# Sixteen late fused units of a 13x13 convolution block as three float32r products of halves, with a root and a raw load in another place

## The edit

The eight units of band 9 and the eight of band 10 (those done in stages 10 and 11 while the convolution still runs) are no longer one float32 matmul each. ScalarE writes a float32r high half of the unit, GpSimd the float32r remainder, VectorE splits the weights of image 1 once, and TensorE adds three float32r products: high by high, low weights by high rows, high weights by low rows. These units are taken two at a time behind a group. Room for four halves of each kind comes from laying `wab`, `vprod` and `lk_all` over buffers that are idle at that time; for that the second residual buffer is cleared and first loaded later. In stage 2 the root of the variance of image 0 is taken ahead of `split_high(3)`. In stage 4 the raw rows of stage 7 are asked for behind the first residual rows of that stage, and in stage 5 those of stage 8 at its head, where it was the other way round.

```diff
--- before.py
+++ after.py
@@ -21,6 +21,7 @@
 
 F32 = mybir.dt.float32
 F16 = mybir.dt.float16
+F32R = mybir.dt.float32r
 ALU = mybir.AluOpType
 ACT = mybir.ActivationFunctionType
 AX = mybir.AxisListType
@@ -87,6 +88,9 @@
 FUS_BANKS = 2
 
 
+HALVES = 4
+
+
 FUSE_STEP = (NQ, 0, NQ, 3 * NQ // 2, 3 * NQ // 2, NQ)
 FUSE_FIRST, FUSE_LATER = 5, 2
 
@@ -120,8 +124,20 @@
 
     k1 = NK if s < S - 1 else NK - 2
     for i in range(n):
-        after[k0 + i * (k1 - k0) // n].append(divmod(first + i, NQ))
+        step = 2 * (i // 2) if s >= S - 2 else i
+        after[k0 + step * (k1 - k0) // n].append(divmod(first + i, NQ))
     return after
+
+
+def split_units():
+
+    return [(s, k, unit) for s in range(S - 2, S) for k in range(NK) for unit in fusions(s)[k] if s == S - 1 or k > 3]
+
+
+def split_index(fs, at):
+
+    units = [unit for _, _, unit in split_units()]
+    return units.index((fs, at)) if (fs, at) in units else None
 
 
 def unit_at(s, n):
@@ -183,7 +199,6 @@
         wq_lo = sb("wq_lo", [128, 3, 128], F16)
         m_base = sb("m_base", [128, 2, 2, 256])
         wf = sb("wf", [128, 3, 4, 256])
-        wab = sb("wab", [128, 3, 2, 256])
 
 
         raw_1 = att_in[:, :, :].rearrange("p k n -> p (k n)")[:, 0:ZI * ZC].rearrange("p (i n) -> p i n", i=ZI)
@@ -195,12 +210,18 @@
         ab = sb("ab", [128, 2, NP])
         y = sb("y", [128, 2, NP, 2])
         rest = sb("rest", [128, 2, PIX])
+        spare = (rest[:, 1, :], att_in[:, :, :].rearrange("p k n -> p (k n)")[:, 0:PIX])
+        vprod = [v[:, 0:NTAP * NT].rearrange("p (n t) -> p n t", t=NT) for v in spare]
+        wab = [v.rearrange("p (e b n) -> p e b n", e=3, b=2) for v in spare]
         cst = sb("cst", [128, NCONST])
-        lk_all = sb("lk_all", [128, ATT * ATT * LK * LK // 128])
+        lk_all = y[:, :, :, :].rearrange("p q n e -> p (q n e)")[:, 0:ATT * ATT * LK * LK // 128]
         taps = sb("taps", [128, NTAP, NT], F16)
-        vprod = sb("vprod", [128, NTAP, NT])
         vtap = sb("vtap", [128, NTAP])
         wx = sb("wx", [128, B, 128])
+        x_hi = sb("x_hi", [128, HALVES, HALF], F32R)
+        x_lo = sb("x_lo", [128, HALVES, HALF], F32R)
+        wx_hi = sb("wx_hi", [128, 128], F32R)
+        wx_lo = sb("wx_lo", [128, 128], F32R)
         a_stats = sb("a_stats", [128, 2 * CHUNKS, 6])
         x_stats = sb("x_stats", [128, 3 * TILES, 6])
         a_st = sb("a_st", [128, 4])
@@ -320,6 +341,10 @@
         placed_rest = sem("placed_rest")
         fuse_done = sem("fuse_done")
         out_ready = sem("out_ready")
+        wx_high = sem("wx_high")
+        wx_low = sem("wx_low")
+        x_high = sem("x_high")
+        x_low = sem("x_low")
 
         block = ctx.enter_context(nc.Block())
 
@@ -410,6 +435,11 @@
 
         def fused(g):
             return fus[:, bank_of(g), 0:HALF] if bank_of(g) < FUS_BANKS else conv[:, 0, 0:HALF]
+
+        def unit_of(fs, at):
+
+            u = unit_at(fs, at)
+            return xr[:, load_of(TPS * fs + u // TA) % R, HALF * (u % TA):HALF * (u % TA) + HALF]
 
         def place_at(s, q, g):
 
@@ -493,13 +523,14 @@
                     sp.wait_ge(static_low, 5)
                 load_x(n)
             load_raw(sp, 4)
-            for i in range(2):
-                load_rest(i)
+            load_rest(0)
+            sp.wait_ge(mids_low, 3)
+            load_rest(1)
             for s in range(S):
                 if s == 2:
                     for k in range(3, CHUNKS):
                         load_chunk(sp, 1, k)
-                if 1 < s < S - 3 and s != T - 1:
+                if 1 < s < S - 3 and s != T - 2:
                     load_raw(sp, s + 3)
                 if s in (T - 1, T):
 
@@ -510,7 +541,7 @@
                 tiles = [TPS * fs + u // TA for fs, u in done]
                 for i in tiles:
                     store(i)
-                    if s == T - 1 and i == tiles[0]:
+                    if s == T - 2 and i == tiles[0]:
                         load_raw(sp, s + 3)
                 for i in tiles:
 
@@ -601,10 +632,10 @@
                         link(ins)
                 link(nc.gpsimd.tensor_tensor(wf[:, 0:3:2, 1:3, :], wf[:, 0:3:2, 1:3, :], m_base[:, :, :, :], ALU.add))
                 link(nc.gpsimd.tensor_tensor(wf[:, XS, 1:3, :], wf[:, XE, 1:3, :], wf[:, XO, 1:3, :], ALU.add), mids_ready)
-                link(nc.gpsimd.tensor_tensor(wab[:, :, :, :], wf[:, :, 0:4:2, :], wf[:, :, 1:4:2, :], ALU.add), mids_ready)
-
-
-            nc.gpsimd.memset(rest[0:XIDT, :, :], 0.0).then_inc(rest_cleared, 1)
+                link(nc.gpsimd.tensor_tensor(wab[b], wf[:, :, 0:4:2, :], wf[:, :, 1:4:2, :], ALU.add), mids_ready)
+
+
+            nc.gpsimd.memset(rest[0:XIDT, 0, :], 0.0).then_inc(rest_cleared, 1)
             nc.gpsimd.memset(zx[:, XS, :, :], 0.0).then_inc(z_cleared, 1)
             pool.wait_ge(mid_loaded, 32)
             nc.gpsimd.tensor_tensor(wf[:, XS, 0:4:3, :], wf[:, XE, 0:4:3, :], wf[:, XO, 0:4:3, :], ALU.add).then_inc(edge_sums, 1)
@@ -617,19 +648,30 @@
             pool.wait_ge(mids_ready, 1)
             pool.wait_ge(z_rest, 4)
             nc.gpsimd.tensor_tensor(eab, ef[:, :, 0:4:2, :], ef[:, :, 1:4:2, :], ALU.add).then_inc(edge_sums, 1)
-            link(nc.gpsimd.tensor_tensor(wab[:, :, :, :], wf[:, :, 0:4:2, :], wf[:, :, 1:4:2, :], ALU.add), mids_ready)
+            link(nc.gpsimd.tensor_tensor(wab[0], wf[:, :, 0:4:2, :], wf[:, :, 1:4:2, :], ALU.add), mids_ready)
             pool.wait_ge(pair_loaded, 16)
             nc.gpsimd.tensor_tensor(wq[:, JAB, :], wq[:, JA, :], wq[:, JB, :], ALU.add).then_inc(pair_sum, 1)
+            def units_low(units):
+                for fs, at in units:
+                    n = split_index(fs, at)
+                    pool.wait_ge(x_high, n + 1)
+                    nc.gpsimd.tensor_tensor(x_lo[:, n % HALVES, :], unit_of(fs, at), x_hi[:, n % HALVES, :], ALU.subtract).then_inc(x_low, 1)
+
+            split = [unit for _, _, unit in split_units()]
             for s in range(2, S):
                 differences(nc.gpsimd, pool, s)
                 split_low(nc.gpsimd, pool, s)
+                if s == 2:
+                    pool.wait_ge(mids_low, 3)
+                    nc.gpsimd.memset(rest[0:XIDT, 1, :], 0.0).then_inc(rest_cleared, 1)
                 if s == T - 1:
                     mids_of(1)
+            units_low(split)
 
         @block.scalar
         def _(act):
             act.dma_start(cst[:, 0:MIX], consts[:, 0:MIX]).then_inc(const_loaded, 16)
-            act.dma_start(lk_all[:, :], lkflat).then_inc(lk_loaded, 16)
+            act.dma_start(lk_all, lkflat).then_inc(lk_loaded, 16)
             load_raw(act, 0, (0,))
 
             def scaled(dst, src, done):
@@ -728,6 +770,14 @@
                         last = nc.scalar.activation(dst, src, ACT.Copy)
                 last.then_inc(placed, 1)
 
+            def unit_high(fs, at):
+
+                n = split_index(fs, at)
+                act.wait_ge(placed, 2 * fs + unit_at(fs, at) % 2 + 1)
+                if n >= HALVES:
+                    act.wait_ge(fuse_done, NQ * fs + at - HALVES + 1)
+                nc.scalar.activation(x_hi[:, n % HALVES, :], unit_of(fs, at), ACT.Copy).then_inc(x_high, 1)
+
             def mids_high_of(b, j):
 
                 act.wait_ge(mids_ready, 2 * b + (2 if j == JAB else 1))
@@ -735,7 +785,7 @@
 
                     act.wait_ge(conv_done, NK * (T - 1) + {JAB: 3, JA: 7, JB: 9}[j])
                 if j == JAB:
-                    scaled(w_hi[:, JAB, :, 0, :, :], wab[:, :, :, :], mids_high)
+                    scaled(w_hi[:, JAB, :, 0, :, :], wab[b], mids_high)
                 else:
                     tap_at = 1 if j == JA else 0
                     scaled(w_hi[:, j, :, 0, tap_at, :], wf[:, :, 2 if j == JA else 1, :], mids_high)
@@ -805,6 +855,10 @@
             pair_low(2)
             share_direct(1)
             odd_columns(3)
+            slots = [(s, k) for s in range(2, S) for k in range(NK)]
+            high_at = {}
+            for s, k, unit in split_units():
+                high_at.setdefault(slots[max(slots.index((s, k)) - 2, slots.index((unit[0] + 1, 0)))], []).append(unit)
             for s in range(2, S):
                 image, t = divmod(s, T)
                 after = fusions(s)
@@ -821,8 +875,8 @@
                         if late:
                             split_high(s + 1)
                         if s == 2:
+                            x_root_of(0)
                             split_high(3)
-                            x_root_of(0)
                             place(1, 0)
                             place(1, 1)
                     if s == T + 2 and k == 1:
@@ -846,6 +900,8 @@
                         place(s, 0)
                         if s == T - 1:
                             mids_high_of(1, JA)
+                    for unit in high_at.get((s, k), ()):
+                        unit_high(*unit)
             place(S - 1, 1)
             for odd in range(2):
```

(26 more changed lines are left out.)

## What the kernel has to compute

```python
# x: (16, 64, 192, 192) float32
def gn(v, G=32, eps=1e-5):
    g = v.reshape(B, G, C // G, H, W)
    m = jnp.mean(g, axis=(2, 3, 4), keepdims=True)
    s = jnp.var(g, axis=(2, 3, 4), keepdims=True)
    return ((g - m) / jnp.sqrt(s + eps)).reshape(v.shape)

def conv_block(x):
    F_att, F_idt = x[:, :16], x[:, 16:]
    pooled = F_att.mean(axis=(2, 3))
    h1 = gelu(pooled @ w1.T + b1)
    k = (h1 @ w2.T + b2).reshape(B, 16, 3, 3)
    out_dk = 0
    for i in range(3):
        for j in range(3):
            out_dk += xp[:, :, i:i + H, j:j + W] * k[:, :, i, j][:, :, None, None]
    out_lk = conv(F_att, lk_filter, padding=6)          # 16 x 16 x 13 x 13
    out = concatenate([out_lk + out_dk, F_idt], axis=1)
    return einsum('bchw,oc->bohw', out, fusion_w) + fusion_b

result = x + conv_block(gn(x))
```

## Where the time went without the edit

| | |
|---|---|
| time, median of 3 runs | 330.09 us (329.59 to 331.01) |
| profiled execution, its own time | 330.41 us |
| span of its slowest core | 328.6 us (eight cores: 324.3 to 328.6) |
| granted TensorE clock, mean by core | 0.989 to 0.997 of full speed |
| busy share of the span | PE 90%, PEld 73%, DVE 63%, ACT 59%, POOL 42% |
| chain that ended last, largest shares | PE conv L1282 44%, PE fus L1364 16%, DMA rest<-in_x 3% |
| DMA | 55.78 MB, mean 170 GB/s |

### Its profile

The page is one execution under the profiler, slowest core; times in us unless marked ns, Lnnn a source line. Parts: engine busy times, 40 slices in busy tenths (PEclk is TensorE's granted clock), DMA queues, the critical chain, the costliest instruction groups (busy, mean ns, idle before and its releaser), DMA issues.

```text
span 328.6 us, 6668 instructions; the slowest of 8 cores (324.3 to 328.6 us)
## 1 busy us (share of the span) xinstructions
PE 294.2 (90%) x2578; PEld 240.1 (73%) x2578; DVE 206.5 (63%) x410; ACT 193.8 (59%) x239; POOL 136.9 (42%) x87
## 2 busy tenths in 40 slices
PE   0136999999699999998999999999999999999992
PEld 0033555559687888986888988999888888888870
DVE  2889989999377376384388698332544543452472
ACT  1066857994797485952893885878854865050020
POOL 4031009855707417895509715555175174000000
PEclk9999999999899999999999999999999999999999
DMA  7999996795165894699599999793068553444456
GB/s 173 295 304 199 209 262 130 167 216 95 48 154 135 197 230 125 145 224 268 142 208 257 229 187 225 194 175 50 2 158 207 141 138 106 120 125 119 120 132 181
DMA packets 40816, 55.78 MB, mean 170 GB/s; under 512 B 4496, under 2 KB 38160, under 8 KB 40784
## 3 DMA queue, kind: packets, MB, share of 16 engines
q1 hardware_dynamic: 39536, 53.78, 70.6%
q10 hardware_dynamic: 1248, 1.57, 1.7%
HBM read 36.46 MB, written 18.87 MB: 168 GB/s over the span
## 4 chain that ended last, share of the span: by engine, by line
PE 62%; DVE 9%; ACT 7%; DMA 4%; issue 4%; POOL 3%; SPq 2%; ACTq 0%; DVEq 0%; POOLq 0%
PE conv L1282 44%; PE fus L1364 16%; DMA rest<-in_x 3%; DVE z_lo L1003 1%; ACT z_f L653 1%; DVE xr L1059 1%; DVE zx L998 1%; DMA out<-xr 1%; ACT xr L728 1%; DVE w_lo L937 1%; POOL wab L620 1%; POOL zd L545 1%; ACT z_hi L710 1%; SPq L348 1%; SPq L389 1%
## 5 line engine op out<-in xcount | busy, mean ns | idle before, releaser
L1282 PE MATMUL conv<-z_lo,w_hi 128*128 128x192 f16 (+1 forms) x660 | 163.7, 248 | 0.0
L1282 PE MATMUL conv<-z_hi,w_hi 128*128 128x192 f16 (+1 forms) x660 | 163.7, 248 | 0.0
L1282 PE MATMUL conv<-z_hi,w_lo 128*128 128x192 f16 (+1 forms) x660 | 163.7, 248 | 0.0
L728 ACT ACTIVATE xr<-y 32x384 f32<-32x384 f32 x92 | 50.7, 551 | 66.8 <-DVE y L1037 65.7
L1059 DVE SCALAR_TENSOR_TENSOR xr<-fus,bias,rest 128x384 f32<-128x384 f32 x94 | 56.9, 614 | 30.7 <-PE fus L1364 26.8
L1364 PE MATMUL fus<-xr,wx 128*128 128x384 f32 x188 | 72.4, 496 | 1.8 <-DVE xr L1059 1.6
L1282 PEld LDWEIGHTS conv<-z_lo,w_hi 128*128 128x128 f16 x660 | 64.7, 98 | 12.3 <-issue 12.1
L1282 PEld LDWEIGHTS conv<-z_hi,w_hi 128*128 128x128 f16 x660 | 65.2, 99 | 7.3
L1282 PEld LDWEIGHTS conv<-z_hi,w_lo 128*128 128x128 f16 x660 | 64.7, 98 | 0.1
L653 ACT ACTIVATE z_f<-z_f,shf,scl 64x2112 f32<-64x2112 f32 (+2 forms) x28 | 46.3, 1668 | 0.4
L878 DVE BATCH_NORM_STATS2 x_stats<-xr 96x6 f32<-96x512 f32 x72 | 44.1, 674 | 1.0 <-DMA xr<-in_x 0.8
(11 more groups left out here) (150 smaller groups left out, 308.2 us busy)
## 6 DMA issues: line engine op xcount, KB each, us to landing
xr<-in_x SPq DMA_DIRECT2D x60, 288.0 KB, 7.8
out<-xr SPq DMA_DIRECT2D x44, 288.0 KB, 3.6
rest<-in_x SPq DMA_DIRECT2D x48, 96.0 KB, 2.8
out<-xr SPq DMA_DIRECT2D x44, 96.0 KB, 3.7
z_f<-in_x SPq DMA_DIRECT2D x28, 132.0 KB, 8.7
xr<-in_x SPq DMA_DIRECT2D x6, 384.0 KB, 10.4
att_in<-in_x SPq DMA_DIRECT2D x6, 384.0 KB, 9.2
xr<-in_wbase SPq DMA_DIRECT2D x1, 1024.0 KB, 15.1
```

The lines of the kernel that those rows point to most:

```text
L728: last = nc.scalar.activation(dst, src, ACT.Copy)
L1282: ins = nc.tensor.matmul(dst[:, :, n0:n1], w, z, start=(first and i == 0 and n == 0), stop=(last and i == len(some) - 1 and n == 2))
```

## Timing with the edit

The kernel now needs 1.5% less time.

The kernel with the change takes 326.26 us (median of 6 runs, 324.66 to 326.62), against 330.87 us for the kernel before in the same series. The ratio is 0.9848, 95% interval 0.982 to 0.9875: 1.5% faster, or 5.0 us of 330.87 by the ratio and 4.6 us by the medians. The interval reaches from 4.1 to 6.0 us.

What follows compares the result with a forecast made beforehand. TensorE was taken to bound the kernel from 154 us to the end. 330.1 - 2.2 - 1.2 - 1.0 = 325.7 us, taken as 326.2 us for half a microsecond of returning waits; range 324.0 to 329.0 us.

Steps and rivals of the forecast that it cites:

- term for the residual rows: Stage 4 loads: residual rows issued ahead of the raw rows should land in time, giving 1.0 us back.
- term for the float32r units: Stages 10 and 11: sixteen units at 0.53 us in place of 0.67 us each give back 2.2 us.
- rival of half that pace: Float32r product at half the float16 pace, 0.33 us: units take 1.0 us, 5.3 us added, 333.2 us; slower given 0.11.
- give-back: Start of stage 11: half a microsecond of the gain may return as waits for low halves.
- term for the root: Stage 2: root of image 0 ahead of stage 3's high halves gives 1.2 us back, still waiting for the variance.

## Review

### Why the prediction was right, and where its terms were off

**The forecast.** 326.2 us were forecast, in a range of 324.0 to 329.0 us, and 326.26 us were measured. That the two agree to 0.1 us is luck, for errors on two sides cancelled: the sum had three gains of 2.2, 1.2 and 1.0 us and half a microsecond given back, 3.9 us in all, taken from a time of 330.1 us. The kernel before measured 330.87 us in the series with the change, and the gain was 4.6 us by the medians and 5.0 us by the ratio 0.9848 (0.982 to 0.9875). So the start was 0.8 us too low and the gain 0.7 to 1.1 us too small.

**The main cause.** The changed kernel is faster because three separate waits of TensorE or costs on it are gone or smaller, and with all three parts undone the kernel is as slow as before: ratio 0.9999 (0.9967 to 1.0031). The largest, when each is undone by itself, is the order of the loads at stage 4 (2.5 us, against 1.3 us for each of the other two). With raw rows ahead of the residual rows again the kernel took 328.87 us, 2.5 us more than the changed one by the ratios; with the new order alone put into the kernel before, that kernel gained 1.5 us (0.9954, 0.9935 to 0.9974). The traces of the slowest cores show why: with the raw rows ahead, the residual rows landed after 10.0 us, VectorE waited 3.5 us for them and TensorE 1.6 us for a bank; with the residual rows ahead, the slowest landing of the stretch took 5.6 us and neither engine waited for it.

**The term for the residual rows was too small.** 1.0 us was forecast, from TensorE's wait of 1.3 us on one core. The step that failed is to take one core's wait for the metric's loss. With the raw rows ahead again, the eight cores of one execution lost 0 to 2.2 us each, 0.9 us on average, and the metric, which is the slowest of the eight, lost 2.5 us. A part that varies costs more there than its mean: over all executions with the raw rows ahead, the slowest core's span was on average 3.0 us above the mean of the cores, and 1.8 us in the changed kernel. The sum also had nothing for the clock behind a long wait. In the execution with all three parts undone one core waited 2.5 us for a bank, its granted clock then fell to means of 0.74 and 0.92 over the windows 155 to 160 and 160 to 165 us, and it lost 4.7 us in all, an estimated 1.7 us of it by the clock (5 x 0.26 + 5 x 0.08). With only the raw rows ahead, the mean clock was 0.990 to 0.992 on 10 of 96 cores, and such a core was the slowest in 6 of 12 executions; in the changed kernel the lowest of 48 is 0.996. That this is the same fall is likely but not shown, since no execution with such a core was traced.

**The term for the float32r units was right in its unit and a little large in its sum.** 0.53 us a unit was forecast and 0.54 us measured, against 0.67 us in float32. Three float32r products of 384 columns went at 0.17 to 0.18 us each (0.20 us for the first behind a group), close to the pace of the float16 products, 83 ns for 192 columns, and 0.165 us from start to start for 384 columns (at 60 us on core 7 of the changed kernel). So the rival of half that pace, 333 us, did not come. The Trainium skill, "TensorE: Matmul & The Clock Gate", section "Back-to-back issue gap", gives N / 2.4 + 2.5 ns at the full clock for a matmul taken by itself. By it, the estimate is 82.5 ns for 192 columns, and the trace's 83 ns agree; for 384 columns it is 162.5 ns, and the float32r products measured 8 to 18 ns more. The same section has about 131 ns for 512 columns in a stream of weight loads and matmuls; this trace differs, with 170 to 180 ns for 384 columns, and the measurement decides. Of 2.1 us (16 x 0.13), the trace and the time show 1.3 us: with float32 units put back the kernel took 1.3 us more, and the last two stages 48.6 us in place of 47.3 us.

**The give-back was named, and it came.** Half a microsecond was set aside for waits for low halves at the start of stage 11. The halves of the first pair of that stage can be made only after the last placement of the band, and GpSimd takes 1.0 us for each. With that one pair back in float32 the two stages took 47.0 us, so the wait cost 0.3 + 2 x 0.13 = 0.56 us. Of 2.0 to 2.1 us less 0.56 us that leaves 0.1 to 0.2 us over the measured 1.3 us, which no row accounts for.

**The term for the root was right in size, for a reason that was mostly missed.** 1.2 us was forecast, as the part of TensorE's idle 2.8 us that does not go to waiting for the variance. With the root put back behind the halves the kernel took 1.3 us more by the ratios, with an interval that leaves anything from nothing to 2.7 us. The idle time itself explains little of it. In one traced execution of each order, the changed kernel and the one with only the root put back, the first fused unit comes 8.0 us behind the variance on average: 8.0 us on every core with the root first, and 6.7 to 9.4 us with the root behind, quicker where the variance is late and slower where it is early. TensorE does not wait for the shift any more, but it waits 1.6 us in place of 0.3 us for the bank of the first fused units. The work of ScalarE is the same in either order, apart from a table load of 1.28 us that the new order takes while ScalarE waits for the variance. The Trainium skill, "ScalarE: Activation LUTs", section "What ACT_TABLE_LOAD costs", has about 1283 ns for such a load, and the trace agrees.

What the forecast left out is the clock. In the profiled executions with the root behind (the kernel before and three others), TensorE stood idle for 2.6 to 2.8 us on 12 cores, and on 6 of them the granted clock then fell, to means of 0.74 to 0.92 over the windows 85 to 90 and 90 to 95 us, which cost 1.6 us (7.6 against 6.0 us from ScalarE's first placement to the first fused unit). In the changed kernel no core had that wait, and all show 1.00 in 90 to 95 us. With only the root put back, three of six executions had a slowest core with a mean clock of 0.986 and took 328.3 us on average, against 327.0 us for the other three. So most of the 1.3 us is likely the clock. It was not separated by a run of its own, and the one traced execution with only the root put back shows no such fall.

**Pairing and buffers.** Taking the units two at a time and laying buffers over others was expected to change nothing, and with only these left the time was that of the kernel before (0.9999, 0.9967 to 1.0031).

### What to carry to other kernels

Where loads of very different urgency go out together, put the small one that the next step waits for ahead of the bulk that is needed three stages later. Here the small one landed after 10.0 us behind the bulk and after at most 5.6 us ahead of it, and that was the largest part of the gain. Where the metric is the slowest of several cores, look at the same wait on all cores before sizing it, for a varying wait costs more than its mean (2.5 us against 0.9 us here). Look also at the granted clock behind each wait of TensorE: behind a wait of 2.5 us the lower clock cost an estimated 1.7 us more. A float32 matmul with 384 columns can be taken as three float32r products of halves at 0.54 in place of 0.67 us, if idle engines make the halves and the first of them is ready in time.

### What the runs showed of the hardware that was not expected

- The same idle time of TensorE, 2.6 to 2.8 us, was followed by a fall of the granted clock on 6 of 12 cores and by none on the other 6. Shorter ones were followed by a fall to 1.2 GHz too: 1.8 us on one core with only the root put back, 2.2 us on one core with only the float32 units put back, and 2.5 us on one core with all three parts undone; 2.3 us on the slowest core of the changed kernel was not. The Trainium skill, "TensorE: Matmul & The Clock Gate", Part 1, says that the window by which activity is judged runs free of the kernel's start; a fall on half of the cores is in keeping with that.
- GpSimd needs 1.0 us to subtract 384 columns of float32 into float32r, and ScalarE 0.52 us to copy as many; 735 columns into float16 took GpSimd 1.6 us.
- A float32 unit of 384 columns leaves two matmul records and takes 0.67 us, a float32r product one record, at about the float16 pace (0.17 to 0.18 us; two float16 products of 192 columns take 0.168 us).
